# A post-norm attention and expert layer on one core: 128 tokens go ahead of their batch, the rows of the maxima go first on the transfer queue

## The chip, the core and the metric

The kernel runs on one core of a Trainium2 chip. The metric is the device time of one execution in microseconds (us). Before the change the median of three runs is 292.25 us (289.25 to 294.72). All engines of the core take part: TensorE (PE in the rows), VectorE (DVE), ScalarE (ACT), GpSimd (POOL) and SyncE (SP), which issues nearly all transfers.

## The reference

Four batches of 512 tokens of width 128 go through an attention layer with 16 heads of width 8, a residual and layer norm, then through one expert of a mixture (the gate is constant, so one expert takes nearly all the weight), a residual and layer norm.

```python
        q = (x @ wq.T + bq).reshape(b, h, t, d)
...
        q, k = (rope(q), rope(k))
        scores = jnp.einsum('bhqd,bhkd->bhqk', q, k) / np.float32(np.sqrt(d))
        p = jax.nn.softmax(scores, axis=-1)
        o = jnp.einsum('bhqk,bhkd->bhqd', p, v)
        o = o.transpose(0, 2, 1, 3).reshape(b, t, m)
        return o @ wo.T + bo
...
        h = jax.nn.relu(jnp.einsum('bsd,edh->ebsh', x, W1) + b1[:, None, None, :])
        y = jnp.einsum('ebsh,eho->ebso', h, W2) + b2[:, None, None, :]
...
    x = _layernorm(x + _L0_attn_ref(x, L0_attn_wq, L0_attn_bq, L0_attn_wk, L0_attn_bk, L0_attn_wv, L0_attn_bv, L0_attn_wo, L0_attn_bo, L0_attn_rot_cos, L0_attn_rot_sin), axis=-1)
```

The reshape is made without a transposition, so a head is 32 consecutive tokens, and each of them gives 16 positions of width 8. The rotation has the same angle at every position, so that only its scale is left in the product of Q and K; it is multiplied into Q (`g_col`).

## The kernel before

**Precision.** Q and K are float32. Each is split into three bfloat16 parts, and six products of parts are taken, so that one score tile is a product over 48 rows (6 terms x 8). `split_first` (L577 to L581, VectorE, batch 0) and `split_qk` (L348 to L352, POOL) make the parts.

**The round trip.** The layout with terms and head width on the partitions is got by a trip through memory: SP stores the parts (L230), reads them back into `q_all` and `k_all` (L258), and slot copies (L387, L388 on POOL, L485, L486 on ACT, L589, L590 on VectorE for the first group) bring a group's four heads into `q_slot` and `k_slot`. V goes out (L251) and comes back (L266) in the same manner. There are two halves of `q_all` and `k_all`, one for even and one for odd batches.

**Groups and steps.** There are 16 groups of four heads, four to a batch; group g uses slot g % 4. A group has 16 score tiles of 128 x 512. A step k issues two of them (L752), and VectorE takes the maximum of each (L596). When a group's maxima are there, POOL splits them into three parts (`split_max`, L374 to L380), VectorE transposes them (L601, behind the fourth tile of the next group), and SP sends these rows to memory (L272) and from there into three further rows of `q_slot` (L275), where they stand as a term -max in the second, transposed product (L760, `st_ps`). That product is made 16 steps later: group g begins it at step 8g + 16. ACT takes its exponential (L506), and TensorE multiplies by V (L772) for the output `o_ps`. TensorE issues everything in the order of the steps, so that a step whose rows are not in yet also holds the score tiles behind it.

**The first sixteen steps** have scores alone, and in them lie the projections of batches 2 and 3 (`late_projections`), each in float32 on all 512 columns. The last of them, and all copies and splits that follow, are waited for at step 16.

**SP's order** is written out: all of batches 0 and 1 and the weights of the expert, then for each group its rows; behind the rows of groups 0 and 1 the stores of batches 2 and 3 with their V, behind those of groups 2 and 6 the reads of batches 2 and 3. SP waits where an instruction waits, and all behind it wait too.

**The end.** The outputs of two groups are normalised and projected together and go through the norm and the expert (`small_stages`), one batch behind the scores; the last batch is done tile by tile at the end.

## Time and profile before

| | |
|---|---|
| median of the runs | 292.25 us |
| profiled execution | 293.28 us |
| its span, first to last instruction | 291.5 us |
| mean granted TensorE clock | 0.881 of 2.4 GHz |
| VectorE busy | 192.3 us, 66% of the span |
| TensorE busy | 217.8 us, 75% |
| ScalarE busy | 172.7 us, 59% |
| VectorE's maxima (L596) | 256 of 679 ns, 160.7 us busy; 47.5 us idle before them |
| chain that ended last | PE 37%, DVE 32%, DMA 12%, ACT 6% |

The span lies within the time of the execution, which has 1.8 us more around it. Busy time of an operation includes its overlap with the next one, so the mean of one can be longer than the distance from one to the next. The idle time of a group of instructions is that of the engine just before them. The granted clock has two levels, 1.2 and 2.4 GHz; the profile gives it as a share of 2.4, so a stretch at 0.5 was wholly at the lower one. Times in a timeline count from the span's start.

### The profile page before, as it was taken

How to read it: one execution, taken by the hardware profiler on the slowest of the kernel's cores; microseconds unless marked ns; L12 is line 12 of the kernel's file. 1: busy time of each engine (PE TensorE's matmuls, PEld its weight loads, DVE VectorE, ACT ScalarE, POOL GpSimd, SP SyncE). 2: the span in 40 equal slices, each digit the busy share in tenths (PEclk: the TensorE clock that was granted, in tenths of full speed). 3: DMA queues.
4: the chain of work that ended last, by engine and by line, in shares of the span. 5: the costliest groups of instructions: out<-in, count | busy, mean ns of one | idle time of the engine just before them, and what ended most of it. 6: DMA issues, size and time to landing. Idle time of an engine off the chain costs nothing.

```text
span 291.5 us, 4004 instructions
## 1 busy us (share of the span) xinstructions
PE 217.8 (75%) x1278; PEld 69.4 (24%) x1278; DVE 192.3 (66%) x393; ACT 172.7 (59%) x321; POOL 99.9 (34%) x194
## 2 busy tenths in 40 slices
PE   3947984039852998888798987979898887986490
PEld 2522330001110121223121332312142231323350
DVE  7416686027971699998988889899879982103304
ACT  3540790026851588877786766778668778673130
POOL 8052174500591031430653408075241307000511
PEclk9995895555996599999999999999999998899756
DMA  5499569755254900005900000100000010000101
GB/s 167 135 210 121 119 206 155 113 167 149 93 165 86 162 12 6 4 1 87 136 4 6 0 7 0 40 5 2 5 3 5 2 40 4 0 0 3 36 0 36
DMA packets 43403, 18.15 MB, mean 62 GB/s; under 512 B 20629, under 2 KB 43286, under 8 KB 43382
## 3 DMA queue, kind: packets, MB, share of 16 engines
q1 hardware_dynamic: 42950, 17.70, 31.3%
q10 hardware_dynamic: 432, 0.20, 0.2%
q8 instruction: 10, 0.16, 0.2%
q14 instruction: 11, 0.09, 0.1%
HBM read 9.24 MB, written 8.65 MB: 61 GB/s over the span
## 4 chain that ended last, share of the span: by engine, by line
PE 37%; DVE 32%; DMA 12%; ACT 6%; issue 5%; SPq 4%; POOL 3%; POOLq 0%; DVEq 0%; ACTq 0%
DVE neg_max L596 24%; PE o_ps L772 14%; PE s_ps L752 8%; DMA k_all<-k_dram 4%; DMA v_dram<-v_nat 4%; PE st_ps L760 3%; ACT probs L506 3%; PE mi_ps L812 2%; PE mi_ps L818 2%; SPq L258 2%; DVE stats L635 1%; PE st_ps L905 1%; SPq L230 1%; DMA q_dram<-q_parts 1%; DMA x_nat<-in_L_attn_x 1%
## 5 line engine op out<-in xcount | busy, mean ns | idle before, releaser
L596 DVE TENSOR_REDUCE neg_max<-s_ps 128x1 f32<-128x512 f32 x256 | 160.7, 679 | 47.5 <-PE s_ps L752 46.9
L506 ACT ACTIVATE probs<-st_ps 128x512 f32<-128x512 f32 x256 | 136.2, 604 | 74.5 <-PE st_ps L760 73.9
L752 PE MATMUL s_ps<-k_slot,q_slot 48*128 48x512 bf16 x256 | 86.7, 416 | 49.0 <-DVE neg_max L596 17.5
L760 PE MATMUL st_ps<-q_slot,k_slot 51*128 51x512 bf16 x256 | 84.4, 405 | 2.7 <-ACT probs L506 2.7
L772 PE MATMUL o_ps<-probs,v_slot 128*32 128x512 f32 x512 | 71.9, 635 | 3.4 <-ACT y_raw L512 2.6
L752 PEld LDWEIGHTS s_ps<-k_slot,q_slot 48*128 48x128 bf16 x256 | 19.7, 96 | 139.2 <-DVE neg_max L596 92.4
L374 POOL CAST m_src<-neg_max 128x16 bf16<-128x16 f32 x16 | 3.2, 198 | 103.9 <-DVE neg_max L596 103.9
L760 PEld LDWEIGHTS st_ps<-q_slot,k_slot 51*128 51x128 bf16 x256 | 19.7, 95 | 13.5 <-ACT probs L506 10.1
L395 POOL TENSOR_SCALAR var_eps<-mv 128x4 f32<-128x4 f32 x8 | 1.8, 228 | 45.4 <-DVE mv L640 45.4
L772 PEld LDWEIGHTS o_ps<-probs,v_slot 128*32 128x32 f32 x512 | 10.5, 110 | 21.1 <-issue 15.1
L365 POOL COPY v_slot<-v_all 128x64 f32<-128x64 f32 x32 | 6.5, 238 | 20.0 <-issue 11.4
L388 POOL COPY q_slot<-q_all 115x1024 bf16<-115x1024 bf16 x12 | 12.5, 1044 | 0.0
L387 POOL COPY k_slot<-k_all 115x1024 bf16<-115x1024 bf16 x12 | 12.5, 1038 | 0.1
L617 DVE TENSOR_TENSOR res<-mi_ps,xT 128x512 f32<-128x512 f32 x3 | 2.1, 684 | 13.2 <-PE mi_ps L818 13.2
L485 ACT COPY k_slot<-k_all 115x1024 bf16<-115x1024 bf16 x3 | 3.2, 1070 | 12.5 <-DMA k_all<-k_dram 12.5
L609 DVE RECIPROCAL y_rec<-mi_ps 128x32 f32<-128x32 f32 x8 | 2.8, 345 | 10.7 <-PE mi_ps L784 10.7
L512 ACT COPY y_raw<-o_ps 128x512 f32<-128x512 f32 x8 | 8.1, 1016 | 1.2 <-PE o_ps L772 1.2
L397 POOL TENSOR_TENSOR rstd<-var_eps,minus_half 128x4 f32<-128x4 f32 x8 | 8.3, 1036 | 0.7
L711 PE MATMUL st_ps<-xT,wT 128*128 128x512 f32 x8 | 6.3, 880 | 0.7 <-ACT wT L461 0.7
L348 POOL TENSOR_TENSOR rest_p<-kf,k_parts 128x512 f32<-128x512 f32 x3 | 3.5, 1157 | 9.6 <-ACT kf L480 9.6
L812 PE MATMUL mi_ps<-xT,w_sb 128*128 128x512 f32 x12 | 6.8, 645 | 0.0
L635 DVE BATCH_NORM_STATS2 stats<-res 128x6 f32<-128x128 f32 x24 | 6.4, 282 | 0.0
(120 smaller groups left out, 205.4 us busy)
## 6 DMA issues: line engine op xcount, KB each, us to landing
q_all<-q_dram SPq DMA_DIRECT2D x6, 384.0 KB, 6.1
k_all<-k_dram SPq DMA_DIRECT2D x6, 384.0 KB, 10.0
q_dram<-q_parts SPq DMA_DIRECT2D x4, 384.0 KB, 3.0
q_dram<-q_parts SPq DMA_DIRECT2D x12, 128.0 KB, 2.8
k_dram<-k_parts SPq DMA_DIRECT2D x4, 384.0 KB, 2.7
x_nat<-in_L_attn_x SPq DMA_DIRECT2D x4, 256.0 KB, 3.5
k_dram<-k_parts SPq DMA_DIRECT2D x4, 256.0 KB, 2.9
v_dram<-v_nat SPq DMA_DIRECT2D x4, 256.0 KB, 6.1
```

The costliest lines, as they stand in the source:

```text
L365: ins = pool.tensor_copy(v_slot[:, q].rearrange("x (p u) k n -> x u p k n", u=2)[:, u, :, :, c0:c0 + DK], v_all[:, b, 8 * u + 2 * q:8 * u ...
L387: pool.tensor_copy(*slot_copy(k_slot, k_all, q, b))
L388: pool.tensor_copy(*slot_copy(q_slot, q_all, q, b)).then_inc(qk_refilled, 1)
L397: pool.tensor_tensor(rstd[:], var_eps[:], minus_half[:], ALU.pow).then_inc(rstd_done, 1)
L506: act.activation(probs[:, kt, 2 * p + u], st_ps[:, n % 3], ACT.Exp).then_inc(exp_done, 1)
L512: act.copy(y_raw[:].rearrange("p (r c) -> p c r", c=C), o_ps[:].rearrange("p (c r) -> p c r", c=C))\
L596: dve.tensor_reduce(neg_max[:, g % G, u, i:i + 1], s_ps[:, n % 3], AX.X, ALU.max, negate=True)\
L635: dve.bn_stats(stats[:, t], res[:, t]).then_inc(stats_done, 1)
L752: pe.matmul(s_ps[:, n % 3], q_slot[U1 * u:U1 * u + KS, q, p, 128 * qt:128 * qt + 128], k_slot[U1 * u:U1 * u + KS, q, p], start=True, stop= ...
L760: pe.matmul(st_ps[:, n % 3], k_slot[U1 * u:U1 * u + KP, q, p, 128 * kt:128 * kt + 128], q_slot[U1 * u:U1 * u + KP, q, p], start=True, stop ...
L772: ins = pe.matmul(o_ps[32 * j:32 * j + 32], v_slot[:, q, j, kt], probs[:, kt, j], start=opens, stop=closes)
L812: pe.matmul(mi_ps[:], w1_sb[:, 128 * m:128 * m + 128], x1T, start=True, stop=True).then_inc(hid_ready, 1)
```

## The change

Four things change together.

- The tokens 0 to 63 and 256 to 319 of batch 0 (group 0 needs no others) are loaded on their own, projected, split (VectorE, `parts_first`), stored and read back before the rest of the batch. The loads of the other inputs are put in another order; some go to ACT's queue.
- On SP the rows of a group come before all bulk transfers but those of batch 0, and a set of bulk transfers stands behind each of the first eight groups' rows. The weights of the expert come behind the rows of group 2.
- Projections of batches 2 and 3 are made by halves of 256 columns, one half in a step. V of batches 0 and 1 moves into the first steps, V of batches 2 and 3 to steps 21 and 29, when the second product is already running. The bias of V is no longer a product on TensorE; POOL adds it (`add_bv`).
- POOL fills the second half of `q_all` and `k_all` later, and adds `bo` to one batch per group, where it added it to all four in one place. ACT's copies stand in a new order.

```diff
+FIRST = 64
...
+        V2_STEP, V3_STEP = 5, 13
...
-            load_x(0)
+            for u in range(2):
+                sp.dma_start(x_first[FIRST * u:FIRST * u + FIRST], x[0, HALF * u:HALF * u + FIRST]).then_inc(ld_first, 16)
             for i, t in enumerate((rot_cos, rot_sin)):
                 row = min(T, t.shape[0] - 1)
-                sp.dma_start(rot[:, i], t[row:row + 1]).then_inc(ld_small, 16)
+                sp.dma_start(rot[:, i], t[row].partition_broadcast(128)).then_inc(ld_rot, 16)
+            load_x(0)
...
+            def write_first():
+                for i in range(3):
+                    for qk, terms in enumerate((Q_TERMS, K_TERMS)):
+                        sp.wait_ge(first_split, (1, 3, 4)[i])
+                        part_out(first_dram[qk], parts_first[:, i, qk], terms, i, first_out)
+
+            def read_first():
+                sp.wait_ge(first_out, 96)
+                sp.wait_ge(all_fill, 2)
+                for qk, whole in enumerate((q_all, k_all)):
+                    for u in range(2):
+                        sp.dma_start(whole[U1 * u:U1 * u + KS, 0, :, 0:FIRST],
+                                     first_dram[qk].rearrange("(c d) t n -> (d t) c n", d=DK)[:, :, FIRST * u:FIRST * u + FIRST])\
+                          .then_inc(qk_first, 16)
...
-            write_q(0)
-            write_k(0)
-            sp.wait_ge(all_fill, 2)
-            read_back(0, 0, 64, qk_first)
-            read_back(0, 64, HALF, qk_in[0])
+            write_first()
+            read_first()
+            write_qk(0)
+            read_back(0, FIRST, 2 * FIRST, qk_second)
+            read_back(0, 2 * FIRST, HALF, qk_in[0])
             write_v(0)
             read_v(0)
-            sp.dma_start(w1_sb[:], w1[E_SEL]).then_inc(ld_ffn, 16)
-            sp.dma_start(w2_sb[:], w2[E_SEL].rearrange("(m p) n -> p m n", p=128)).then_inc(ld_ffn, 16)
-            for m in range(2):
-                sp.dma_start(b1_sb[:, m:m + 1], b1[E_SEL, 128 * m:128 * m + 128].rearrange("(p o) -> p o", o=1)).then_inc(ld_ffn, 16)
-            write_k(1)
-            write_q(1)
-            sp.wait_ge(all_fill_1, 2)
-            read_back(1, 0, HALF, qk_in[1])
-            write_v(1)
-            read_v(1)
             for g in range(NG):
                 rows_to_slot(g)
-                if g in (0, 1):
-                    write_k(g + 2)
-                    write_q(g + 2)
-                    write_v(g + 2)
-                    read_v(g + 2)
-                if g == 2:
-
-                    sp.wait_ge(slot_0, 1)
+                if g == 0:
+                    write_qk(1)
+                    for i, w in enumerate((bo, b2[E_SEL])):
+                        sp.dma_start(bias_bc[:, i], w.partition_broadcast(128)).then_inc(ld_bias, 16)
+                elif g == 1:
+                    sp.wait_ge(all_fill_1, 2)
+                    read_back(1, 0, HALF, qk_in[1])
+                    write_v(1)
+                elif g == 2:
+                    read_v(1)
+                    write_qk(2)
+                    sp.dma_start(w1_sb[:], w1[E_SEL]).then_inc(ld_ffn, 16)
+                    sp.dma_start(w2_sb[:], w2[E_SEL].rearrange("(m p) n -> p m n", p=128)).then_inc(ld_ffn, 16)
+                    for m in range(2):
+                        sp.dma_start(b1_sb[:, m:m + 1], b1[E_SEL, 128 * m:128 * m + 128].rearrange("(p o) -> p o", o=1))\
+                          .then_inc(ld_ffn, 16)
+                elif g == 3:
+
+                    sp.wait_ge(q_slot_0, 1)
                     sp.wait_ge(slots_first, 3)
                     read_back(2, 0, HALF, qk_in[2])
-                if g == 6:
+                    write_v(2)
+                elif g == 4:
+                    read_v(2)
+                    write_qk(3)
+                elif g == 5:
+                    write_v(3)
+                elif g == 6:
                     sp.wait_ge(qk_refilled, G)
                     read_back(3, 0, HALF, qk_in[3])
+                elif g == 7:
+                    read_v(3)
...
+            pool.memset(q_all[:, 0].rearrange("p c n -> p (c n)").bitcast(F32), 0.0).then_inc(all_fill, 1)
             pool.memset(m_src[:], 0.0).then_inc(consts_ok, 1)
             pool.memset(minus_half[:], -0.5).then_inc(consts_ok, 1)
-            pool.memset(k_all[:, 1].rearrange("p c n -> p (c n)").bitcast(F32), ONES).then_inc(all_fill_1, 1)
-            pool.memset(q_all[:, 1].rearrange("p c n -> p (c n)").bitcast(F32), 0.0).then_inc(all_fill_1, 1)
...
+            def add_bv(b):
+                pool.wait_ge(v_copied, b + 1)
+                pool.tensor_tensor(v_nat[:, b], v_nat[:, b],
+                                   bv_perm[:].unsqueeze(1).to_broadcast([128, TILES, D]), ALU.add).then_inc(v_nat_ok, 1)
...
+            pool.wait_ge(bv_ok, 1)
             split_qk(1)
-            pool.wait_ge(v_in[0], 64)
+            add_bv(0)
+            add_bv(1)
+            pool.memset(k_all[:, 1].rearrange("p c n -> p (c n)").bitcast(F32), ONES).then_inc(all_fill_1, 1)
+            pool.memset(q_all[:, 1].rearrange("p c n -> p (c n)").bitcast(F32), 0.0).then_inc(all_fill_1, 1)
+            pool.wait_ge(consts_ok, 2)
             pool.wait_ge(v_zero, 1 + G)
-            for q in range(G):
-                ins = copy_v(q, 0)
-            ins.then_inc(v_zero, 1)
-            pool.wait_ge(consts_ok, 2)
             for g in range(NG):
                 split_max(g)
-                if g in (0, 2):
-                    split_qk(2 + g // 2)
-                if g == 1:
-                    pool.wait_ge(ld_bias, 16 * N_BIAS)
-                    for b in range(B):
-                        pool.wait_ge(xT_ps_ok, b + 1)
-                        pool.tensor_tensor(x_nat[:, b], x_nat[:, b], bias_bc[:, 0].unsqueeze(1).to_broadcast([128, TILES, D]),
-                                           ALU.add).then_inc(x_bo_ok, 1)
+                if g == 0:
+                    split_qk(2)
+                    first_v(0)
+                    first_v(1)
+                elif g == 1:
+                    first_v(2)
+                    first_v(3)
+                    split_qk(3)
+                elif g in (2, 3):
+                    add_bv(g)
+                if 3 <= g < 3 + B:
+                    add_bo(g - 3)
...
+            copy_x(1)
+            evacuate_q(1)
+            evacuate_k(1)
+            act.wait_ge(qk_first, 64)
+            act.copy(*slot_copy(k_slot, k_all, 0, 0)).then_inc(k_slot_0, 1)
+            evacuate_v(0)
+            copy_x(2)
+            evacuate_q(2)
+            evacuate_k(2)
+            act.wait_ge(qk_second, 64)
+            first_slots(1)
+            evacuate_v(1)
+            copy_x(3)
+            evacuate_q(3)
             act.wait_ge(qk_in[0], 64)
-            first_slots(1)
-            evacuate(2)
             first_slots(2)
+            evacuate_k(3)
             first_slots(3)
-            evacuate(3)
-            act.wait_ge(wT_ps_ok, 2)
-            act.copy(wT[:, 3], o_ps[:, 0:128]).then_inc(wT_ok, 1)
+            act.wait_ge(woT_ps_ok, 1)
+            act.copy(wT[:, 3], o_ps[:, 0:128]).then_inc(woT_ok, 1)
...
+            dve.wait_ge(first_ps_ok, 1)
+            dve.tensor_scalar(full_first[:, 0], st_ps[:, 2, 0:2 * FIRST], g_col[:], bq_g[:], ALU.mult, ALU.add).then_inc(first_full, 1)
+            dve.wait_ge(first_ps_ok, 2)
+            dve.tensor_scalar(full_first[:, 1], s_ps[:, 0, 0:2 * FIRST], bqk[:, 1:2], None, ALU.add).then_inc(first_full, 1)
+            dve.wait_ge(first_full, 2)
+            dve.tensor_copy(parts_first[:, 0], full_first[:]).then_inc(first_split, 1)
...
-                if k == 1:
-                    project_q(2)
-                elif k == 2:
-                    transpose_x(3)
-                elif k == 3:
-                    project_k(2)
-                elif k == 4:
-                    project_v(2)
-                elif k == 6:
-                    project_q(3)
-                elif k == 8:
-                    project_k(3)
-                elif k == 9:
-                    project_v(3)
-                elif k == 10:
+                first, second = range(TILES // 2), range(TILES // 2, TILES)
+                if k in (0, 1):
+                    project_v(0, second if k else first)
+                elif k in (7, 8):
+                    project_v(1, first if k == 7 else second)
+                elif k in (2, 9):
+                    if k == 9:
+                        pe.wait_ge(v_copied, 2)
+                    transpose_x(2 + k // 9)
+                elif k in (3, 10):
+                    project_q(2 + k // 10, 0, HALF)
+                elif k in (4, 11):
+                    project_q(2 + k // 10, HALF, T)
+                elif k in (5, 12):
+                    project_k(2 + k // 10, 0, HALF)
+                elif k in (6, 13):
+                    project_k(2 + k // 10, HALF, T)
+                elif k == 14:
                     pe.wait_ge(wo_ok, 4)
-                    pe.wait_ge(xT_ok, B)
-                    pe.transpose(o_ps[:, 0:128], wo_perm[:], ident[:]).then_inc(wT_ps_ok, 1)
+                    pe.wait_ge(xT_ok, 3)
+                    pe.transpose(o_ps[:, 0:128], wo_perm[:], ident[:]).then_inc(woT_ps_ok, 1)
+                elif k - OFF in (V2_STEP, V3_STEP):
+                    project_v(2 if k - OFF == V2_STEP else 3, range(TILES))
```

Where the order of instructions moves, the difference shows it better. The first place is SP around the rows of group 0. Before (L230 stores parts, L258 reads them back, L251 and L266 are V, L272 and L275 the rows):

```order
L230 DMA k_dram<-k_parts 128x3x512
L230 DMA k_dram<-k_parts 128x2x512
L230 DMA k_dram<-k_parts 128x512
L230 DMA q_dram<-q_parts 128x3x512
L230 DMA q_dram<-q_parts 128x512 x3
L258 DMA q_all<-q_dram 48x16x256 x2
L258 DMA k_all<-k_dram 48x16x256 x2
L251 DMA v_dram<-v_nat 128x4x128
L266 DMA v_all<-v_dram 32x16x32 x4
L272 DMA m_dram<-m_rows 4x32x32 x2
L275 DMA q_slot<-m_dram 3x1024 x2
```

In the changed kernel (L306 and L309 are the rows, L252 stores parts, L292 reads them back, L285 and L300 are V), from the V of batch 0 to the V store of batch 1:

```order
L285 DMA v_dram<-v_nat 128x4x128
L300 DMA v_all<-v_dram 32x16x32 x4
L306 DMA m_dram<-m_rows 4x32x32 x2
L309 DMA q_slot<-m_dram 3x1024 x2
L252 DMA q_dram<-q_parts 128x3x512
...
L306 DMA m_dram<-m_rows 4x32x32 x2
L309 DMA q_slot<-m_dram 3x1024 x2
L292 DMA q_all<-q_dram 48x16x256 x2
L292 DMA k_all<-k_dram 48x16x256 x2
L285 DMA v_dram<-v_nat 128x4x128
```

All of batch 1 stood ahead of the rows of group 0; now its stores stand behind these and its reads behind the rows of group 1.

The second place is POOL between the split of batch 1 and the split of the maxima of group 0. Before (L352 ends the split of Q, L365 copies V into its slot, L374 begins the split of the maxima):

```order
L350 CAST q_parts<-rest_p 128x512
L352 TENSOR_TENSOR q_parts<-rest_p,q_parts 128x512
L365 COPY v_slot<-v_all 128x2x4x8 x8
L374 CAST m_src<-neg_max 128x2x8
L376 TENSOR_TENSOR m_res<-neg_max,m_src 128x16
```

In the changed kernel (L409 adds the bias of V to batches 0 and 1, L481 and L482 fill the second halves, L424 begins the split of the maxima):

```order
L395 CAST q_parts<-rest_p 128x512
L397 TENSOR_TENSOR q_parts<-rest_p,q_parts 128x512
L409 TENSOR_TENSOR v_nat<-v_nat,bv_perm 128x512 x2
L481 MEMSET k_all 128x2048
L482 MEMSET q_all 128x2048
L424 CAST m_src<-neg_max 128x2x8
L426 TENSOR_TENSOR m_res<-neg_max,m_src 128x16
```

The copies of V have gone behind the split of the maxima, and the two additions and two fills have come ahead of it.

## Rows read from the trace of the kernel before

**Rows 1.** Timeline of DVE; start, us, then [idle before <- what ended it].

```profile
21.27 0.91 DVE L589 COPY k_slot<-k_all 115x1024 bf16<-115x1024 bf16 x1 [6.13 <-DMA k_all<-k_dram]
...
23.62 2.48 DVE L596 TENSOR_REDUCE neg_max<-s_ps 128x1 f32<-128x512 f32 x4 [0.70 <-PE s_ps L752]
...
40.20 0.23 DVE L601 STREAM_TRANSPOSE m_rows<-m_src 128x64 bf16<-128x64 bf16 x1
...
63.69 2.48 DVE L596 TENSOR_REDUCE neg_max<-s_ps 128x1 f32<-128x512 f32 x4 [14.97 <-PE s_ps L752]
66.09 0.23 DVE L601 STREAM_TRANSPOSE m_rows<-m_src 128x64 bf16<-128x64 bf16 x1
...
77.88 0.23 DVE L601 STREAM_TRANSPOSE m_rows<-m_src 128x64 bf16<-128x64 bf16 x1
78.04 7.42 DVE L596 TENSOR_REDUCE neg_max<-s_ps 128x1 f32<-128x512 f32 x12
93.78 2.48 DVE L596 TENSOR_REDUCE neg_max<-s_ps 128x1 f32<-128x512 f32 x4 [8.32 <-PE s_ps L752]
...
119.70 0.23 DVE L601 STREAM_TRANSPOSE m_rows<-m_src 128x64 bf16<-128x64 bf16 x1
```

**Rows 2.** Timeline of SP's queue; start and length of the issue.

```profile
17.75 0.87 SPq L258 DMA_DIRECT2D k_all<-k_dram  x2
...
46.24 2.52 SPq L251 DMA_DIRECT2D v_dram<-v_nat  x1
56.50 1.90 SPq L266 DMA_DIRECT2D v_all<-v_dram  x4
58.44 1.19 SPq L272 DMA_DIRECT2D m_dram<-m_rows  x2
61.03 0.57 SPq L275 DMA_DIRECT2D q_slot<-m_dram  x2
61.65 1.58 SPq L230 DMA_DIRECT2D k_dram<-k_parts  x3
...
88.85 1.09 SPq L272 DMA_DIRECT2D m_dram<-m_rows  x2
91.35 0.57 SPq L275 DMA_DIRECT2D q_slot<-m_dram  x2
92.04 0.89 SPq L258 DMA_DIRECT2D q_all<-q_dram  x2
...
96.44 2.35 SPq L272 DMA_DIRECT2D m_dram<-m_rows  x2
104.30 0.57 SPq L275 DMA_DIRECT2D q_slot<-m_dram  x2
```

**Rows 3.** Two slices: length, busy by engine, granted clock, DMA share, GB/s.

```profile
30.00:32.50 2.50, 2.50 (x7) 0.50 (x6) 1.48 (x3) 1.62 (x2) 0.00 (x0) 0.81 0.26 59
...
87.50:90.00 2.50, 0.00 (x0) 0.00 (x0) 0.00 (x0) 0.00 (x0) 1.05 (x2) 0.79 0.65 103
```

**Rows 4.** The chain that ended last, in order of time: start, us.

```profile
15.16 2.57 DMA k_dram<-k_parts
```

**Rows 5.** DMA packets from 19 to 20 us, and from 48 to 50.

```profile
DMA packets 1101, 0.14 MB, mean 140 GB/s; under 512 B 1101, under 2 KB 1101, under 8 KB 1101
...
DMA packets 602, 0.30 MB, mean 150 GB/s; under 512 B 16, under 2 KB 602, under 8 KB 602
```

**Rows 6.** Groups by form on ACT and POOL: busy us, mean ns, idle before.

```profile
L472 ACT ACTIVATE q_parts<-st_ps,bq_g,g_col 128x512 bf16<-128x512 f32 x4 | 3.1, 785 | 3.4 <-DVE bq_g L574 3.1 <-PE st_ps L711 0.3
...
L482 ACT COPY v_nat<-st_ps 128x512 f32<-128x512 f32 x4 | 2.4, 604 | 1.0 <-PE st_ps L723 1.0
...
L432 POOL TENSOR_TENSOR x_nat<-x_nat,bias_bc 128x512 f32<-128x512 f32 x4 | 4.9, 1262 | 0.0
...
L374 POOL CAST m_src<-neg_max 128x16 bf16<-128x16 f32 x16 | 3.2, 198 | 103.9 <-DVE neg_max L596 103.9
...
L331 POOL MEMSET k_all<- 128x2048 f32 x1 | 1.8, 1795 | 0.0
```

## What is predicted, and why

> **What bounds the kernel now.** I read the maxima on VectorE first. One score tile's maximum follows the next at 7.42/12 = 0.618 us [rows 1], 256 of them, so a group of 16 tiles with its transposition takes 10.05 us when nothing is missing. But VectorE stands still for 14.97 us before the tile at 63.69 and for 8.32 us before the one at 93.78 [rows 1]. These are step 16 and step 32, the first that need the rows of the maxima of group 0 and of group 2 in `q_slot`. The transposition of group 0 is done at 40.2 [rows 1].
>
> The queue says why. SP, which issues in order, has the V store of batch 1 at 46.24 and then waits for its landing until 56.50; the rows of group 0 are behind that and start at 58.44, their second half at 61.03 [rows 2]. Group 2 is the same: the rows are transposed at 77.88, go out at 88.85 and reach `q_slot` by an issue at 91.35 [rows 1, 2]. From that last issue to the next maximum 2.4 to 2.7 us pass (61.03 to 63.69, 91.35 to 93.78), and from the first issue of rows to the second 2.5 us [rows 1, 2].
>
> The clock comes after. TensorE's granted clock is at the lower level (1.2 GHz) when work begins again and rises in the slice 30 to 32.5 (0.81, work since 23); in the slice 87.5 to 90 (0.79) it falls while the engine stands idle [rows 3]. So each long wait also costs slow steps behind it.
>
> From the fifth transposition on (119.70, [rows 1]) the two kernels issue the same work in the same places, so I carry the sum to that point and leave the other 171.8 us of the span as they are. I call S(g) the first maximum after the wait for the rows of group g (S(0) = 63.69, S(2) = 93.78), and the transposition of group g+1 follows S(g) by 2.4 us (63.69 to 66.09) [rows 1].
>
> **The change part by part.**
> *First scores.* Before, the last pieces of K land 2.57 us after 15.16, the last reads are issued from 17.75 and the first maximum is at 23.62 [rows 1, 2, 4]. Now 128 tokens go alone. By my estimate the bias of Q, a small load with two issues more ahead of it on SP, lands at about 6.4, and seven short VectorE operations, six of them on 128 or 256 columns, give the last piece at 8.5. Six stores at 0.53 an issue (three took 1.58, [rows 2]) end at 10.9 with the last of them waiting for its piece, landing 2.6 later at 13.5; four reads take 2.1 to issue, 2.65 more to land (17.75 + 0.87 to the copy at 21.27, [rows 1, 2]), 18.3. From that copy to the maximum it was 2.35; the two slot copies now run side by side on two engines, 0.8 less. First maximum at 20.0, 3.6 earlier. The nearest case without gain is 23.62, the best 18.5.
>
> The first read moves 128-byte packets. In the trace these run at 140 GB/s, against 150 for 512-byte packets [rows 5], so 0.39 MB take 2.8 us and lie within the landing above. The Trainium skill's page DMA: Bandwidth & Descriptors, section Why small descriptors are slow, charges about three cycles per packet on top of one per 32 bytes. By that, 7 cycles for 128 bytes against 19 for 512, I estimate 102 GB/s, 3.9 us, a first maximum 1.1 later and a sum of 277.5. The rows here contradict it in size, and I keep 140.
>
> *The sixteen steps of scores alone.* Before, 20 tiles took 16.6 us (23.62 to 40.20), 4.2 more than 20 x 0.618, through the low clock and whole projections of 512 columns between the tiles. Halves fit better into a step, but the V of batches 0 and 1 comes in, and TensorE idles before the first score as it did. I take the same 16.6: tile 20 at 36.6.
>
> Then a new wait. The split of group 0's maxima on POOL, which the transposition behind tile 20 waits for, now stands behind two additions of `bv`, the second needing V of batch 1 (projected in step 8, so at about 35.0), and two memsets that used to be done among POOL's first operations. Copy 0.60 on ACT, addition 1.26, two memsets of 1.80, split four times 0.2 and handing over, 1.1 [rows 6]: 35.0 + 0.6 + 1.3 + 3.6 + 1.1 = 41.6, transposition at 41.8. VectorE waits 5.2 us there; TensorE, two tiles ahead, runs dry, and I charge the slow steps once more with 3.0. Twelve tiles are 7.4. S(0) = 41.8 + 7.4 + 3.0 + 0.4 = 52.6. ACT's queue (Q and K of batch 3, four operations of up to 0.79 [rows 6], and two pairs of slot copies) ends at about the same time. SP is free for rows 0 by about 38, and these need 41.8 + 0.3 + 2.5 + 2.5 = 47.1, so they are hidden. S(0) is 11.1 earlier. Bounds: 47 with neither dry spell nor memsets in the way; 58 if the first scores gain nothing and ACT is late.
>
> *Rows first, one bulk set per group.* Rows no longer wait for SP, but they do lie in the DMA rings behind the set issued after the last rows. The trace has this: the read-back of batch 2 is issued at 92.04, rows 3 at 96.44, and their second half goes only at 104.30, 12.3 us after the read-back began [rows 2]. With a V store behind it (0.26 MB at 150 GB/s, 1.5 rounded, [rows 5]) 13.8.
> Group 1: the set before is stores of Q and K, over by then. Transposition 52.6 + 2.4 = 55.0, second half 57.7, in time.
> Group 2: read-back from 58.4, second half at 72.2, S(2) = 74.7; without the wait it were 52.6 + 20.1 = 72.7. 2.0 late.
> Group 3: SP issues V reads (1.9, [rows 2]), six stores (3.3) and four small loads (2.0) before the rows, till 79.9; second half 82.4, S(3) = 84.9, on time within 0.3.
> Group 4: read-back and V store from 83.1, second half 96.9, S(4) = 99.4 where 94.9 were free. 4.5 late, and TensorE starts slow: 2.0.
> Fifth transposition 99.4 + 2.4 + 2.0 = 103.8, against 119.70: 15.9 us.
> V of batches 2 and 3 now lies in steps 21 and 29, some 1.2 us of TensorE each; the waits for groups 2 and 4 cover them. Without that cover they cost 2.4. The additions of `bo` (1.26 each, [rows 6]) lie on POOL beside 10-us groups. POOL's refill in group 2 waits for V reads that SP issues behind the rows, landing at about 77; the split of group 3 follows at 78.5, no later than SP comes to it.
>
> **Sum.** The profiled execution took 293.28 us, 1.03 above the median of 292.25. 293.28 - 15.9 = 277.4; against the median 276.4.
>
> **The rivals.**
> A, the bulk does no harm: S(0) = 47 and sets that end before the rows come. Then the fifth transposition is at 47 + 40.2 + 2.4 + 2.4 (V) = 92, 27.7 earlier, 264.6 by the median; halfway to it 270. For it: rows have the 12 tiles from their transposition on, 7.4 us, before they are due, so sets only 2 and 4.5 us shorter would leave no wait. Against: S(0) = 47 needs POOL to reach the split in time, with 1.26 and 3.6 us queued ahead of it [rows 6], and the read-back took its 12.3 us. 0.22, 262 to 270.
> B, the beginning gains little: first maximum at 23, ACT late with the slots of batch 0, S(0) = 58, the rest as above: 5.4 later, 281.8. 0.13, 281 to 286.4.
> C, within 2% (286.4 to 298.1): B and a read-back set 3 us longer each time. 0.08.
> D, slower: the rows pay for the bulk in front of them every time. Place: steps 32, 40 and 48. From the forecast 21.7 us more are needed, so the two read-back sets would each have to take some 24.7 instead of 13.8, or the V reads that POOL waits for come as much later. Nothing in the trace is near that: the longest set shown is 12.3 [rows 2]. Beyond that point each further us per set costs two. 300 us, 0.04.
>
> **Numbers.** Forecast 0.53, own range 270 to 281. Predicted 276.4 us, 265 to 286: that leaves out a third of A, and C and D, 0.19. Two per cent, about what a measurement of this kernel tells from no change, is 5.8 us. Faster 0.53 + 0.22 + 0.13 = 0.88, same 0.08, slower 0.04.
>
> **What would show it.** First maximum near 20; one wait of VectorE of about 5 us before the first transposition, put down to POOL; S(0) near 52.6 and no idle of 15 us; a wait before step 32 of about 2 and before step 48 of 4 to 5 us, both ended by the second half of the rows; fifth transposition at 104; from there to the end 171.8 as before. It would be wrong if the first transposition came as late as 50, if a wait beyond 6 us stood at steps 32 to 48, or if the stretch behind the fifth transposition changed by more than 2 us.

## The result, and the profile after

The changed kernel takes 280.15 us (median of four runs, 279.78 to 281.70) where the kernel before takes 291.69 beside it: a ratio of 0.9641, 95% interval 0.9563 to 0.9719. Timed once more (e10 below) it was 279.22 against 291.37, 0.9615 (0.9542 to 0.9689). The forecast was 276.4. Medians here take all executions, while ratios leave out those that lie well above the fastest of their kernel, so a ratio can differ a little from the quotient of two medians.

The profiled execution took 279.78 us, its span 278.0 (before 291.5). From its page, the clock by slices and the costliest group:

```profile
PEclk9995555569999985999999999999999999999868
...
L695 DVE TENSOR_REDUCE neg_max<-s_ps 128x1 f32<-128x512 f32 x256 | 161.3, 679 | 33.8 <-PE s_ps L863 33.4
```

A maximum takes 679 ns on average in both kernels; the idle time before the maxima fell from 47.5 us to 33.8, about as much as the span (13.5). In the chain that ended last, DMA had 12% before and has no share now.

The timeline of DVE, which answers to [rows 1] (start, us, then the idle time before and what ended it):

```profile
21.09 1.29 DVE L695 TENSOR_REDUCE neg_max<-s_ps 128x1 f32<-128x512 f32 x2 [1.33 <-PE s_ps L863]
...
36.35 1.29 DVE L695 TENSOR_REDUCE neg_max<-s_ps 128x1 f32<-128x512 f32 x2 [2.01 <-PE s_ps L863]
...
43.96 0.24 DVE L700 STREAM_TRANSPOSE m_rows<-m_src 128x64 bf16<-128x64 bf16 x1 [4.63 <-POOL m_src L430]
...
54.25 2.48 DVE L695 TENSOR_REDUCE neg_max<-s_ps 128x1 f32<-128x512 f32 x4 [1.22 <-PE s_ps L863]
56.65 0.23 DVE L700 STREAM_TRANSPOSE m_rows<-m_src 128x64 bf16<-128x64 bf16 x1
...
64.14 4.97 DVE L695 TENSOR_REDUCE neg_max<-s_ps 128x1 f32<-128x512 f32 x8 [1.10 <-PE s_ps L863]
...
75.22 4.97 DVE L695 TENSOR_REDUCE neg_max<-s_ps 128x1 f32<-128x512 f32 x8 [1.10 <-PE s_ps L863]
...
103.22 2.48 DVE L695 TENSOR_REDUCE neg_max<-s_ps 128x1 f32<-128x512 f32 x4 [4.03 <-PE s_ps L863]
105.62 0.23 DVE L700 STREAM_TRANSPOSE m_rows<-m_src 128x64 bf16<-128x64 bf16 x1
...
119.40 0.23 DVE L700 STREAM_TRANSPOSE m_rows<-m_src 128x64 bf16<-128x64 bf16 x1
```

The idles of 14.97 and 8.32 us are gone. New ones are 2.01 before tile 16 (the slots of group 1, made late in ACT's queue), 4.63 before the first transposition (POOL), 1.22 at step 16 (ACT's queue, which ends at 53.3), 1.10 twice (V of batches 2 and 3, projected at steps 21 and 29), and 4.03 at step 48.

From here on I name a transposition by its group. The first, at 43.96, is that of group 0; the one that the prediction calls the fifth is that of group 5, the sixth by count. It is at 105.62, 14.1 us earlier than in [rows 1]. That of group 6 is at 119.40, where before it was at 130.71, 11.3 earlier, and from there on every transposition up to 230.76 (242.09 before) is 11.3 earlier. The other 2.2 us of the span lie behind the last transposition: from 245 to 250 the kernel before ran at a granted clock of 0.66. That end takes 47.2 us here and 46.5 to 47.8 in eleven other profiled executions; it takes 49.4 in that execution of before and 49.5 in one of e11, at a clock of 0.53 from 232.5 to 235. So it comes with the execution, and I don't count it to the change.

SP's queue, answering to [rows 2]:

```profile
60.11 0.89 SPq L292 DMA_DIRECT2D q_all<-q_dram  x2
...
69.30 1.08 SPq L306 DMA_DIRECT2D m_dram<-m_rows  x2
74.61 0.56 SPq L309 DMA_DIRECT2D q_slot<-m_dram  x2
...
87.12 0.90 SPq L292 DMA_DIRECT2D q_all<-q_dram  x2
...
92.08 3.48 SPq L306 DMA_DIRECT2D m_dram<-m_rows  x2
100.78 0.56 SPq L309 DMA_DIRECT2D q_slot<-m_dram  x2
```

The rows of group 2 are issued as soon as they are there (69.30 behind the transposition at 69.03), but their second half comes 14.5 us after the read-back of batch 1 began (60.11 to 74.61) and 13.7 after that of batch 2 (87.12 to 100.78). The second is the wait at step 48. Between the two, from 74.61 to 87.12, SP has issue behind issue, and the rows of group 3, transposed at 80.37, go out at 83.93.

Slices of the changed kernel, answering to [rows 3] (length; busy us and count of PE, PEld, DVE, ACT, POOL; granted clock; DMA share; GB/s):

```profile
17.50:20.00 2.50, 0.00 (x0) 0.00 (x0) 1.11 (x2) 2.42 (x4) 0.61 (x1) 0.98 1.14 284
20.00:22.50 2.50, 2.03 (x8) 1.17 (x8) 1.29 (x2) 0.37 (x1) 2.35 (x3) 0.50 1.00 350
...
57.50:60.00 2.50, 2.48 (x12) 0.38 (x14) 1.76 (x3) 1.16 (x2) 2.22 (x4) 0.50 0.07 7
60.00:62.50 2.50, 2.37 (x16) 0.46 (x16) 1.94 (x4) 1.90 (x4) 1.09 (x1) 0.83 0.42 116
...
102.50:105.00 2.50, 2.40 (x12) 0.63 (x16) 1.78 (x3) 1.75 (x4) 0.99 (x2) 0.50 0.87 180
```

TensorE stands idle for 3.0 us before the first score (17.46 to 20.47); the clock falls to its lower level there and stays at it until the slice at 60. In the slices up to 42.5 TensorE's records fill 1.7 to 2.5 us of 2.5, in the one at 42.5 (the wait for POOL) 0.2, and then 1.4 to 2.5. Behind the wait at step 48 it is low again up to the slice at 110 (0.59).

POOL ahead of the first transposition, answering to [rows 6]:

```profile
38.17 1.27 POOL L409 TENSOR_TENSOR v_nat<-v_nat,bv_perm 128x512 f32<-128x512 f32 x1 [10.95 <-ACT v_nat L540]
39.38 1.80 POOL L481 MEMSET k_all<- 128x2048 f32 x1
41.12 1.80 POOL L482 MEMSET q_all<- 128x2048 f32 x1
...
43.71 0.22 POOL L430 TENSOR_TENSOR m_src<-m_res,m_src 128x16 bf16<-128x16 f32 x1
```

POOL stands for 10.95 us at V of batch 1, and the split of the maxima of group 0, the last of which ends at 34.3, waits in line behind an addition and two fills.

### The profile page after: what moved, and what is told of

It is laid out like the page before. It is cut to its first block, busy times and chain, and to the rows that moved or that the text cites. A ratio compares the mean times of both kernels' runs of the same rounds, so it can differ in the third digit from the quotient of the medians.

```text
span 278.0 us, 4042 instructions
## 1 busy us (share of the span) xinstructions
PE 216.8 (78%) x1281; PEld 71.5 (26%) x1281; DVE 193.0 (69%) x398; ACT 172.4 (62%) x319; POOL 107.0 (38%) x199
## 4 chain that ended last, share of the span: by engine, by line
PE 40%; DVE 31%; issue 8%; ACT 6%; POOL 5%; POOLq 0%; DVEq 0%; ACTq 0%
DVE neg_max L695 24%; PE o_ps L883 15%; PE s_ps L863 10%; PE st_ps L871 3%; ACT probs L582 3%; PE mi_ps L927 2%; PE mi_ps L933 2%; DVE stats L733 1%; PE st_ps L1025 1%; DVE res L716 1%; PE mi_ps L910 1%; ACT y_raw L588 1%; PE mi_ps L897 1%; POOL v_nat L409 1%; PE st_ps L819 1%
## 5 line engine op out<-in xcount | busy, mean ns | idle before, releaser
L695 DVE TENSOR_REDUCE neg_max<-s_ps 128x1 f32<-128x512 f32 x256 | 161.3, 679 | 33.8 <-PE s_ps L863 33.4
L863 PE MATMUL s_ps<-k_slot,q_slot 48*128 48x512 bf16 x256 | 85.8, 429 | 31.9 <-DVE neg_max L695 18.8
L883 PE MATMUL o_ps<-probs,v_slot 128*32 128x512 f32 x512 | 70.8, 626 | 3.2 <-ACT y_raw L588 2.3
L424 POOL CAST m_src<-neg_max 128x16 bf16<-128x16 f32 x16 | 3.2, 198 | 80.1 <-DVE neg_max L695 80.1
L437 POOL COPY k_slot<-k_all 115x1024 bf16<-115x1024 bf16 x12 | 12.5, 1038 | 4.7 <-DMA k_all<-k_dram 4.7
L438 POOL COPY q_slot<-q_all 115x1024 bf16<-115x1024 bf16 x12 | 12.5, 1043 | 0.0
L810 PE MATMUL st_ps<-xT,wT 128*128 128x256 f32 (+1 forms) x12 | 8.1, 773 | 2.5 <-ACT xT L521 2.2
L409 POOL TENSOR_TENSOR v_nat<-v_nat,bv_perm 128x512 f32<-128x512 f32 x4 | 5.1, 1268 | 11.0 <-ACT v_nat L540 11.0
L526 ACT ACTIVATE q_parts<-st_ps,bq_g,g_col 128x512 bf16<-128x512 f32 x3 | 2.3, 777 | 11.0 <-PE st_ps L810 11.0
L819 PE MATMUL st_ps<-xT,wT 128*128 128x256 f32 (+1 forms) x12 | 7.5, 727 | 0.0
```

Of the source, the lines that this page charges most:

```text
L409: pool.tensor_tensor(v_nat[:, b], v_nat[:, b], bv_perm[:].unsqueeze(1).to_broadcast([128, TILES, D]), ALU.add).then_inc(v_nat_ok, 1)
L437: pool.tensor_copy(*slot_copy(k_slot, k_all, q, b))
L438: pool.tensor_copy(*slot_copy(q_slot, q_all, q, b)).then_inc(qk_refilled, 1)
L695: dve.tensor_reduce(neg_max[:, g % G, u, i:i + 1], s_ps[:, n % 3], AX.X, ALU.max, negate=True)\
L810: ins = pe.matmul(st_ps[:, 0, n0:n1], wT[:, 0], xT[:, b, n0:n1], start=True, stop=True)
L819: ins = pe.matmul(st_ps[:, 1, n0:n1], wT[:, 1], xT[:, b, n0:n1], start=True, stop=True)
```

## The experiments

Two questions: which part of the change gives the gain, and where the 3.7 us between forecast and result went. The theory after reading: the order of the transfers gives all of it, and the rest gives back at five places what it wins at the beginning. The rivals are that the early tokens carry part of the gain, and that the slow clock or the halves alone explain the difference. "Before" beside a run is that kernel on the same chip in the same rounds: 289.7 for the first four, 291.4 for e5 to e8, 291.4 for e9 to e11, 291.2 for e12. The intervals of e1 to e4, e7 and e11 overlap that of the changed kernel or its repetition, so each of these gains is read from its trace, one profiled execution to a run, together with the times.

**e1_pool: POOL's line.**

```diff
             split_qk(1)
             add_bv(0)
-            add_bv(1)
-            pool.memset(k_all[:, 1]...
-            pool.memset(q_all[:, 1]...
...
                 if g == 0:
+                    add_bv(1)
+                    pool.memset(k_all[:, 1]...
+                    pool.memset(q_all[:, 1]...
                     split_qk(2)
```

> The change with one edit: on POOL the second addition of bv and the two fills come behind the split of the maxima of group 0 instead of ahead of it. If POOL's queue makes VectorE's wait of 4.63 us before the first transposition (43.96), that wait goes, the transposition comes at about 39.4, TensorE does not run dry, and step 16 begins at about 50 instead of 54.25; the rows of group 4 then bound step 48 no later than now, less 4 us: 4 us faster than the change, about 276. Rival: ACT's queue (Q, K and slots of batch 0 and 3) holds step 16 in any case: the transposition comes early, step 16 stays at 53 to 54 and the time within 1 us of 280.

275.35 us (274.65 to 276.49), ratio 0.9521 (0.9439 to 0.9602). Its DVE:

```profile
38.91 0.23 DVE L700 STREAM_TRANSPOSE m_rows<-m_src 128x64 bf16<-128x64 bf16 x1
...
50.17 2.48 DVE L695 TENSOR_REDUCE neg_max<-s_ps 128x1 f32<-128x512 f32 x4 [1.22 <-PE s_ps L863]
```

The first transposition waits for nothing, S(0) is at 50.17 instead of 54.25, 4.1 us earlier, and the time falls by about as much (3.9 to 4.8 between the medians).

**e2_warm: TensorE's idle before the first score.**

```diff
             project_q(1, 0, T)
             project_k(1, 0, T)
+            for i in range(3):
+                pe.matmul(mi_ps[:], wT[:, 0], xT[:, 0], start=True, stop=True)
```

> The change with three more 512-column products on TensorE behind the last projection of batch 1, into a bank that nobody reads then; nothing else differs. They fill the 3.0 us in which TensorE stood idle before the first score (17.46 to 20.47) and the granted clock fell. If that idle time is why the first sixteen steps run at the lower clock, the first eight steps take 1.25 us each instead of 1.69, tile 16 is issued about 2 to 3.5 us earlier (then ACT's slot copies hold it), and the kernel is 2 to 4 us faster. Rival: the steps of scores and half projections give too little work to keep the clock up, it falls all the same within the first steps, and the time is within 1 us of the change, or slower by the work added.

275.66 us (273.73 to 278.93), ratio 0.9496 (0.9386 to 0.9605). The slices of it:

```profile
17.50:20.00 2.50, 2.50 (x7) 0.95 (x5) 1.33 (x3) 2.50 (x5) 0.36 (x1) 1.00 1.14 280
20.00:22.50 2.50, 2.21 (x13) 1.28 (x12) 1.51 (x3) 0.48 (x1) 2.35 (x3) 1.00 1.01 354
30.00:32.50 2.50, 0.53 (x2) 0.11 (x2) 0.65 (x2) 1.91 (x3) 0.00 (x0) 0.85 1.25 155
```

and its DVE:

```profile
20.99 9.66 DVE L695 TENSOR_REDUCE neg_max<-s_ps 128x1 f32<-128x512 f32 x16 [1.13 <-PE s_ps L865]
32.61 1.29 DVE L695 TENSOR_REDUCE neg_max<-s_ps 128x1 f32<-128x512 f32 x2 [1.96 <-PE s_ps L865]
```

With three products whose results nobody reads, the clock stays at 1.00, and the first 16 maxima take 9.66 us without a gap, where they took 13.25 (21.09 to 36.35 less the wait of 2.01). It falls in the next idle, at the slots of group 1. So the idle before the first score is what the slow beginning hangs on; e5 and e6 below, with the same three products and that second idle mended, hold 1.00 up to 42.5 and 40. The gain between the medians is 3.6 to 4.5 us, with runs from 273.7 to 278.9.

**e3_whole: no halves.**

```diff
-                    project_q(2 + k // 10, 0, HALF)
-                elif k in (4, 11):
-                    project_q(2 + k // 10, HALF, T)
+                    project_q(2 + k // 10, 0, T)
...
```

(K and V likewise.)

> The change with its projections made whole: V of batches 0 and 1 in steps 0 and 7, Q and K of batches 2 and 3 in steps 3, 5, 10 and 12, each where its first half stood; the rest as changed. Halves are meant to keep VectorE fed. If the low clock in the steps (0.5 from 17.9 to 60.9) comes from the halves, the clock rises again near 31 as it did in the old kernel, and the first transposition and step 16 come 1 to 3 us earlier. Rival: the clock stays at 0.5, VectorE waits longer behind each whole projection and catches up in the free steps, so that tile 20 comes at the same time within 1 us and the time stays within 1 us of 280; it could cost 1 to 2 us.

275.63 us (274.33 to 277.12), ratio 0.9519 (0.9438 to 0.9599). The granted clock stays low up to 61 as before, so the halves are not why it does; but the rival's time (within 1 us of 280) did not come either. The transposition of group 1 is at 54.60, where it is at 56.65 and 57.51 in the two profiled executions of the changed kernel (the result above and e10), and that of group 5 at 103.74 instead of 105.62 and 106.56. At the low clock a step with a half takes 1.69 us (22.80 to 24.49 in the changed kernel, for two maxima that would need 1.24), and twelve steps have one; whole projections slow fewer steps. By halves the change loses 2 to 3 us by the traces, 3.6 to 4.5 between the medians. From group 5 to group 6 e3 takes 12.31 us instead of 13.78, but so does e10, the changed kernel itself, so that is no gain of e3.

**e4_rows_only and e11_rows_again: the order alone.** The kernel before, with SP's order changed and nothing else (the weights of the expert stay early).

```diff
-            write_k(1)
-            write_q(1)
...
             for g in range(NG):
                 rows_to_slot(g)
-                if g in (0, 1):
...
+                if g == 0:
+                    write_k(1)
+                    write_q(1)
+                elif g == 1:
+                    sp.wait_ge(all_fill_1, 2)
+                    read_back(1, 0, HALF, qk_in[1])
+                    write_v(1)
...
```

> The old kernel with the order on SP alone changed: the rows of each group first, the bulk of batches 1 to 3 one set behind each of the first eight groups' rows, as in the change; the first scores, the projections, POOL and ACT as they were. If the gain is the order on SP, step 16 begins when its maxima are there, near 49.5 (the old first transposition is at 40.2 and the last maximum before step 16 ended at 48.7), 14 us earlier than in the old kernel and some 4 earlier than in the change, and the kernel comes to 276 to 281, as fast as the whole change or faster. Rival: the early start and the smaller steps are needed for the gain, and the order alone gives half of it or less, 286 or more.

> The kernel before with the new order of transfers alone, as e4_rows_only. Theory 'the rest of the change costs a few us as it stands' (POOL's wait, the slow clock, the halves): 273 to 279, 2 to 6 us under e10_after_again. Rival 'the rest is worth nothing either way': within 1 us of e10_after_again.

> The changed kernel once more, beside e11_rows_again on one chip, since the two were timed on different chips so far: 279 to 282 by every theory.

e4 took 276.46 us (273.32 to 278.97), ratio 0.9451 (0.9349 to 0.9554); e11 275.30 (273.44 to 279.81), 0.9461 (0.9356 to 0.9567); beside e11 the changed kernel took 279.22 (278.37 to 279.94). One part of the change gives at least as much as all of it. The difference of 3.9 us is not large against the spread of the rows-only kernel (its runs lie at 273 to 274 and at 277 to 280, and its intervals overlap those of the changed kernel), but none of eight runs exceeds the median of the changed kernel by more than 0.6 us. The profiled executions are the longest of each four. In that of e11 no wait stands at step 16, whose first maximum is the 13th of this row, at 53.7 (2.4 before the transposition of group 1 at 56.10):

```profile
46.52 9.66 DVE L604 TENSOR_REDUCE neg_max<-s_ps 128x1 f32<-128x512 f32 x16 [3.11 <-PE s_ps L760]
```

In e4 it is at 55.8. That is not the 49.5 that I expected: the transposition of group 0 comes at 43.18 in e11 and at 45.33 in e4, where in the execution of before it came at 40.20 with the same instructions of TensorE. There the clock had risen in the slice at 30 and stayed up until the one at 42.5; in e4 it stayed at 0.50 up to 62, and in e11 it was up for 3 us only.

**e8_undo_order: everything but the order.** The changed kernel with the weights and all of batch 1 ahead of the rows of group 0 again, and the read-back of batch 2 behind those of group 2. It is not the old order to the letter: V of batches 2 and 3, which the changed kernel projects later, goes behind the rows of groups 2 and 3.

```diff
+            write_qk(1)
+            sp.wait_ge(all_fill_1, 2)
+            read_back(1, 0, HALF, qk_in[1])
+            write_v(1)
+            read_v(1)
             for g in range(NG):
                 rows_to_slot(g)
                 if g == 0:
-                    write_qk(1)
+                    write_qk(2)
...
```

> The changed kernel with the transfers back in the order of before: the FFN weights and the whole of batch 1 ahead of the rows of group 0, the writes of batches 2 and 3 behind the rows of groups 0 and 1, the read-back of batch 2 behind those of group 2. The 128 tokens, the halves and the orders on POOL and ACT stay as changed. Theory 'the order is the gain': the rows of group 0 stand behind batch 1 again, S(0) at 62 or later, time 286 to 291, within 2% of before. Rival 'the early start pays by itself': 279 to 283.

290.05 us (287.74 to 291.15, ten runs), ratio 1.0039 (0.9979 to 1.0099): no change from before. Its DVE:

```profile
64.07 2.48 DVE L692 TENSOR_REDUCE neg_max<-s_ps 128x1 f32<-128x512 f32 x4 [11.42 <-PE s_ps L860]
```

and its SP:

```profile
48.74 2.19 SPq L285 DMA_DIRECT2D v_dram<-v_nat  x1
56.82 1.90 SPq L300 DMA_DIRECT2D v_all<-v_dram  x4
58.76 1.25 SPq L306 DMA_DIRECT2D m_dram<-m_rows  x2
```

The first maximum comes 2.6 us earlier than in [rows 1] (21.03), and S(0) at 64.07 against 63.69, since the rows of group 0 stand behind batch 1 again. The long wait before step 32 does not come back; one of 5.93 us stands before step 40 instead, where the rows of group 3 go out behind the read-back and V of batch 2. An early start ends in the next wait.

**e7_spread: less bulk in front of the rows of group 4.** Half of the read-back of batch 2 goes one group later, its V with it.

```diff
-                    read_back(2, 0, HALF, qk_in[2])
-                    write_v(2)
+                    read_back(2, 0, HALF, qk_in[2], slice(0, 1))
                 elif g == 4:
+                    read_back(2, 0, HALF, qk_in[2], slice(1, 2))
+                    write_v(2)
+                elif g == 5:
                     read_v(2)
                     write_qk(3)
-                elif g == 5:
                     write_v(3)
```

> The changed kernel with only that halving. Theory: the wait of 4.0 us at step 48 falls under 1 us, the fifth transposition at about 102 and the sixth at 113 to 114 where 119.40 was, time 274 to 276. Rival 'it is not the queue' (a wait for refilled slots or for the clock): S(4) stays at 103, time 279 to 281.

273.53 us (272.38 to 274.51), ratio 0.9434 (0.9295 to 0.9572), some 6 us below the changed kernel (5.7 and 6.6 between the medians). Its SP:

```profile
87.58 0.89 SPq L292 DMA_DIRECT2D q_all<-q_dram  x2
92.46 1.08 SPq L306 DMA_DIRECT2D m_dram<-m_rows  x2
94.99 0.56 SPq L309 DMA_DIRECT2D q_slot<-m_dram  x2
95.59 0.89 SPq L292 DMA_DIRECT2D k_all<-k_dram  x2
```

and its DVE:

```profile
92.66 9.94 DVE L696 TENSOR_REDUCE neg_max<-s_ps 128x1 f32<-128x512 f32 x16
```

The second half of the rows comes 2.5 us after the first instead of 8.7. No wait at step 48 is left, the transpositions of groups 5 and 6 are at 102.52 and 113.53, and the clock is at 1.00 in every slice from 65 to 125. The rows of group 5, with the other half and the V store ahead of them, go out at 102.78 and their second half at 105.27, on time too.

**e12_other_queue: the same bulk from another queue.**

```diff
-                    read_back(2, 0, HALF, qk_in[2])
...
+                if e == 22:
...
+                            act.dma_start(whole[U1 * u:U1 * u + KS, 0, :, 0:HALF],
+                                          dram[2].rearrange("(c d) t n -> (d t) c n", d=DK)[:, :, HALF * u:HALF * u + HALF])\
+                               .then_inc(qk_in[2], 16)
```

> The changed kernel with the read-back of batch 2 (the four transfers of 1.57 MB behind the rows of group 3) issued by ACT, on its own queue, about when SP issued it; the rows stay on SP's. Theory 'in line behind it': the rows of group 4 wait because they are in the same queue; by the Trainium skill's page DMA: Bandwidth & Descriptors, section Queues, rings and completion order, each DMA engine takes packets of its queues in turn. Then the stores of these rows pass the read-back, the wait at step 48 (4.0 us) falls under 1.5 us, time 274 to 277. Rival 'the engines are simply full' (the same page, section Issuing engines are not separate DMA queues: another issuing engine saves only the issue): the wait stays at 3 to 4 us, time 279 to 282, or more if ACT's exponentials come late by its four issues.

280.38 us (276.96 to 283.16), as the changed kernel; the wait at step 48 is 3.60. The issues of both queues:

```profile
87.59 0.98 ACTq L611 DMA_DIRECT2D q_all<-q_dram  x2
...
88.61 2.04 ACTq L611 DMA_DIRECT2D k_all<-k_dram  x2
...
92.92 1.07 SPq L306 DMA_DIRECT2D m_dram<-m_rows  x2
102.22 0.55 SPq L309 DMA_DIRECT2D q_slot<-m_dram  x2
```

My theory of a line within one queue fell. The rows go out alone on SP's queue at 92.92 (the V store ahead of them, issued at 87.30, landed in 3.1 us), and still take 9.3 us to land, until the read-back of the other queue is over. The packets by queue (q10 is ACT's, q1 SP's; count, MB, time of the packets as a share of 16 engines), first from 92 to 99 us, then from 99 to 101:

```profile
q10 hardware_dynamic: 2004, 1.01, 126.1%
```

```profile
q10 hardware_dynamic: 288, 0.14, 67.3%
q1 hardware_dynamic: 232, 0.01, 13.1%
```

So the rows' own packets run only when the read-back is ending: the data waits, not only the report of its landing. The Trainium skill's page DMA: Bandwidth & Descriptors, section Issuing engines are not separate DMA queues, says that another issuing engine saves only the time of the issue; this run agrees. Its section Queues, rings and completion order has two rules: that each engine takes packets of its queues in turn, which by itself would have let the rows through, and that a semaphore's increment lands only after every earlier write of that engine across its queues, which would hold their completion back. By the packets the rows were not taken in turn with the read-back, and the second rule is not needed to explain the wait. Whether the rows waited in the DMA engines or before their packets were handed to these, no run here tells.

**e5_mended, e6_mended_spread and e9_rows_spread: the losses mended.** e5 joins e1 and e2 and makes the slots of group 1 before K of batch 2 is evacuated; e6 adds the spread of e7; e9 is e4 with that spread, without early tokens.

```diff
             evacuate_q(2)
-            evacuate_k(2)
             act.wait_ge(qk_second, 64)
             first_slots(1)
+            evacuate_k(2)
```

> The changed kernel with three things mended before its 32nd maximum: the addition for batch 1 and the two fills go behind the split of group 0 on POOL, three extra products fill PE before the first score, and ACT makes the slots of group 1 before it evacuates k of batch 2. Theory 'three separate losses': the POOL wait (4.6 us), the slow clock of the prologue (about 4.5) and most of the 2.0 at tile 16 come off one after the other, T(0) at 35 to 36, S(0) at 46 to 47, time 268.5 to 271. Rival 'they cover each other': the rows of group 4 come no earlier because they wait for bulk that is not moved by any of it, S(4) stays at 98 to 99 and the time at 274 to 276. The wait at step 48 stays at 3 to 4 us by both.

> The kernel e5_mended, and the set behind the rows of group 3 is halved: of the read-back of batch 2 the q half stays there, the k half and the store of V go behind the rows of group 4, the rest behind the rows of group 5. Theory 'rows behind a read-back of 13.8 us': the wait at step 48 (3 to 4 us) falls under 1 us and the slow clock after it (about 2 us up to the next transposition) goes too, 4 to 6 us below e5_mended, 263 to 267. Rival 'moved on': the rows of group 5 or the slots of batch 2 wait instead, gain under 2 us.

> The kernel before with the new order of transfers alone, and the set behind the rows of group 3 halved as in e6_mended_spread. Theory 'the early 128 tokens pay once their losses are mended': here they are missing, so the first maximum stays at 23.6 and the time comes to 268 to 272, 5 us or more above e6_mended_spread (263.1). Rival 'the order is all there is': 263 to 266, as much as e6_mended_spread without any of the rest.

e5: 267.80 us (267.06 to 268.35), ratio 0.9247 (0.9146 to 0.9349). e6: 263.11 (261.04 to 266.24), 0.9063 (0.8886 to 0.9241). e9: 270.28 (266.81 to 273.37), 0.9270 (0.9164 to 0.9377). DVE of e6:

```profile
20.77 12.05 DVE L696 TENSOR_REDUCE neg_max<-s_ps 128x1 f32<-128x512 f32 x20 [1.13 <-PE s_ps L866]
32.73 0.25 DVE L701 STREAM_TRANSPOSE m_rows<-m_src 128x64 bf16<-128x64 bf16 x1
...
42.22 2.48 DVE L696 TENSOR_REDUCE neg_max<-s_ps 128x1 f32<-128x512 f32 x4 [2.09 <-PE s_ps L866]
...
90.36 0.24 DVE L701 STREAM_TRANSPOSE m_rows<-m_src 128x64 bf16<-128x64 bf16 x1
...
101.38 0.24 DVE L701 STREAM_TRANSPOSE m_rows<-m_src 128x64 bf16<-128x64 bf16 x1
```

The first 20 tiles run without a gap, S(0) is 12.0 us earlier than in the changed kernel, and the transposition of group 6 18.0. The rest of the change, worth nothing or a loss as written, comes to some 7 us once mended (e6 against e9, on different chips, with intervals that overlap). That is not shown to be the early tokens: e6 also has the three extra products of e2, and in the profiled execution of e9 the clock is at 0.50 from 25 to 62. e9 with such products was not run. e6 beats both kernels.

## Why the prediction was right in kind, and where its 3.7 us are

**What held.** The mechanism: the two long waits were the rows standing behind bulk, and rows first takes both away. e8 and e4 show it from both sides. The new wait on POOL (5.2 said, 4.63 measured) and the one at step 48 (4.5 said, 4.03 measured) stand where the forecast put them, and the read-back set was sized nearly right (13.8 said; 14.5 and 13.7 measured). Rivals A and B did not come: A's S(0) of 47 needed POOL to reach the split in time, and it didn't. e6 later reaches 263.11, about A's time, by giving A its two conditions, and the higher clock at the beginning besides. B's late slots cost 1.22 us at step 16, not 5. In one thing the mechanism was too narrow: I had the rows in line behind the set on their own queue, and e12 shows that another queue does not help.

**The terms that were mis-sized.** Carried to the transposition of group 6, the forecast has 103.8 + 11.0 = 114.8, and the trace 119.40, 4.6 later. These split so:
- 1.65 up to S(0) (54.25 for 52.6), the slow clock at the beginning. The first maximum is 1.1 later than said, since the last piece is ready 2 us later than estimated. I let the clock rise in the first steps as in [rows 3]; it stayed at 0.50 up to 60, and the 20 tiles took 18.2 us instead of 16.6, the wait of 2.01 at the slots of group 1 included, which I had not seen. e2 takes the cause away: 16 tiles in 9.66. The 16.6 themselves came from one execution; in e4 and e9, with the same first steps, the clock does not rise there, and the same 20 tiles take 21.7.
- 0.2 between S(0) and the transposition of group 5, by two errors that cancel. Up to S(4) it is 2.2 late, and that is the path of the transfers: from the read-back of batch 1 to the second half of the rows 14.5 for 13.8, from there to the read-back of batch 2 12.5 (74.61 to 87.12) for 10.9, since SP's own issues take longer than I summed. V of batches 2 and 3 was to lie under the waits for groups 2 and 4; it lies open, 1.10 twice, and the wait of 2.0 for the rows of group 2 did not come. That moves VectorE only, and by the trace S(4) waits for the transfers all the same. Against the 2.2, the 2.0 of slow clock that I charged ahead of the transposition of group 5 did not fall there.
- 2.8 behind it. The slow steps after the wait at step 48 come between the transpositions of groups 5 and 6 (13.78 us instead of 11.01), where I had said that nothing changes. e7, without the wait, has 11.01 there. So this clock was charged one stretch too early, 2.0 for 2.8.

The profiled execution of e10 has 118.87 there, 4.1 late: 2.5 up to S(0), 0.3, and 1.3 behind group 5. So the slow steps behind step 48 can also cost less than the 2.0 charged, while the beginning and the path of the transfers are late in both.

Taken whole, the stretch from the transposition of group 5 to the end is 172.4 for 171.8, under my mark of 2 us, but only because the slow end of the execution of before hides the 2.8. By the profiled executions the forecast is missed by 2.4 us (279.78 for 277.4), which is the 4.6 less those 2.2 at the end. By the medians it is 3.75, because the execution of before lay 1.03 above its median and that of the changed kernel 0.37 below its own.

**What I had not asked** is what each part gives by itself. I added 11.1 us at S(0) to a start that was 2.5 earlier and an order that freed the rows, as one. The order alone brings S(0) to 53.7 and 55.8 in the two profiles, where the changed kernel has 54.25 and 55.10; the early start wins 2.5 us and loses 4.6 at POOL.

## What to carry to other kernels

Small urgent transfers go first, and what counts is not only the issue order: here a read-back in flight held them until it ended, on the same queue (8.7 us) and from another one (9.3). So size each bulk set to the time until the next urgent one. An earlier start was worth nothing until the next wait was gone (e8): undo each part of a change alone before crediting it. And look for an idle of TensorE ahead of a long stretch of work that then runs at the lower clock; filling one of 3.0 us with work that nobody reads was worth about 4 us here.

## What was not expected of the hardware

- The granted clock stayed at its lower level for 40 us (20 to 60), of which in the first 22 TensorE's records fill 1.7 to 2.5 us of each 2.5, and three products of 512 columns in the idle ahead of it kept it at the upper one until the next idle. In the kernel before it rose at 30 in one execution, and with the same instructions of TensorE stayed at 0.50 in e4 and e9. Which property of the work decides was not tried.
- The same two products took 1.12 us in one execution and 2.07 in another at the same time and the same granted clock of 1.00. The first line is TensorE in e2_warm, the second in e5_mended (e7 and e10 have 2.07 too, the result above 1.13):

```profile
15.73 1.12 PE L810 MATMUL st_ps<-xT,wT 128*128 128x512 f32 x2 [1.13 <-ACT xT L521]
```

```profile
15.77 2.07 PE L810 MATMUL st_ps<-xT,wT 128*128 128x512 f32 x2 [1.13 <-ACT xT L521]
```

  It delays the first maximum of that execution of e5 to 22.49 (20.77 in e6), so 1.7 of the 4.7 us between e5 and e6 may be this and not the spread. Its cause stays open. So does that of the spread of the rows-only kernel's runs; a clock that rises in some executions and not in others would give one, but only long executions were profiled.
- Rows on an empty queue took 9.3 us for 16 KB while another queue's read-back ran, and 2.5 us without it; from 92 to 99 us not one packet of their queue ran.
